# Eight-layer network on eight cores: a third buffer for C rows, one scaling in four on VectorE, selectors behind the router, a new order of steps

### What is the reference?

```python
h = layernorm(x); for both directions:
    xp = silu(causal_conv(xz[:Di]));  dt, Bm, Cm = split(xp @ W_xproj)
    delta = softplus(dt @ W_dt + b_dt);  A = -exp(A_log)      # Di = 256, N = 16
    dA  = exp(delta[..., None] * A)                            # decay
    dBx = delta[..., None] * Bm[:, :, None, :] * xp[..., None] # input
    h = dA_t * h + dBx_t;  y_t = sum_n h[:, n] * C_t[n]        # scan over 512 tokens
    y = (y + xp * D) * silu(z);  out = x + y @ W_out + b_out
...
gates = softmax(xf @ gate_w); the two largest of 8 experts are mixed   # first expert layer
```

### What does the change do?

Four things. A third buffer for rows of C lies in the place of `W_in` (so the copy for state 2 waits until both lanes are done with that weight). VectorE scales the last of the four tiles, a step ahead, and reads and writes the columns of the two halves in turn. GpSimd builds the selectors when the router's weights are there, not already when the Mamba part is mixed. The strings of `TURNS` are new for all five engines.

```diff
+SCALED_BY_VECTOR = 1
-SCANS = ("scan_start", "scan_second", "scan_even", "scan_odd", "scan_end")
+SCANS = ("scan_start", "scan_second", "scan_row0", "scan_row1", "scan_row2", "scan_end")
+C_ROWS = 3
...
 TURNS = {   # all strings replaced
...
-        CB = lambda s, n: ar(s, RING + 5120 + 512 * (n % 2), 512)
+        CB = lambda s, n: ar(s, RING + 5120 + T * (n % C_ROWS), T) if n % C_ROWS < 2 else w("W_in", T * s, T)
...
-            if n >= 2:
-                yield
-                nc.sync.wait_ge(c.sem("state_c"), c.past("state_c", 1))
-            nc.sync.dma_start(CB(s, n), rows_dram[s][1, n:n + 1, :].to_broadcast([P, T])).then_inc(c.raises(f"c_row{n % 2}", 16), 16)
+            if n == 2:
+                yield
+                for k in c.lanes():
+                    nc.sync.wait_ge(k.filled(3), k.fill_past(3, RAISES["mamba_dir"]["bank3"] - 1))
+            if n >= C_ROWS:
+                yield
+                nc.sync.wait_ge(c.sem("state_c"), c.past("state_c", C_ROWS - 1))
+            nc.sync.dma_start(CB(s, n), rows_dram[s][1, n:n + 1, :].to_broadcast([P, T])).then_inc(c.raises(f"c_row{n % C_ROWS}", 16), 16)
...
+            pe.wait_ge(c.sem("scaled_too"), c.past("scaled_too") if n else c.nth("scaled_too"))
             for t in range(NT):
                 for h in range(2):
                     last = pe.matmul(product(s)[:, h * T + t * P:h * T + (t + 1) * P], scaled(s, n, t)[:, h * P:(h + 1) * P], I,
...
-            for t in range(NT):
+            for t in range(NT - SCALED_BY_VECTOR):
                 last = a.activation(scaled(s, n, t), dx_turned(s, t), ACT.Identity, scale=rows_turned(s)[:, t, n:n + 1])
...
+        def scale_too(c, s, n):
+
+            spread = lambda ap: ap.rearrange("p (h d) -> p d h", h=2)
+            for t in range(NT - SCALED_BY_VECTOR, NT):
+                last = v.tensor_scalar(spread(scaled(s, n, t)), spread(dx_turned(s, t)), rows_turned(s)[:, t, n:n + 1], None, ALU.mult)
+            last.then_inc(c.raises("scaled_too"), 1)
+
         def scan_v(c, s, n):
+            if n == 0:
+                yield
+                for b in (0, 2, 3):
+                    v.wait_ge(c.drained(b), c.fill_past(b))
+                for k in c.lanes():
+                    v.wait_ge(k.filled(0), k.fill_past(0, RAISES["mamba_dir"]["bank0"]))
+                scale_too(c, s, n)
+            if n < NS - 1:
+                yield
+                if n:
+                    v.wait_ge(c.sem("product"), c.past("product"))
+                scale_too(c, s, n + 1)
             yield
...
-                g.wait_ge(k.sem("mixed"), k.past("mixed"))
+                g.wait_ge(k.sem("weighed"), k.past("weighed"))
             g.memset(selectors, 0.0).then_inc(setup["zeroed"], 1)
```

More of the change, by code:

```diff
@@ L106 @@
                   "rows_out": 16, "bank0": 3, "bank1": 1, "bank2": 3, "bank3": 3},
[L107 to L111, removed]
+    "scan_start": {"decay_ready": 1, "product": 1, "state": 1, "state_c": 1, "scaled": 1, "scaled_too": 2, "c_row0": 16},
+    "scan_second": {"decay_ready": 1, "product": 1, "state": 1, "state_c": 1, "scaled": 1, "scaled_too": 1, "c_row1": 16},
+    "scan_row0": {"decay_ready": 1, "product": 1, "state": 1, "state_c": 1, "summed": 1, "scaled": 1, "scaled_too": 1, "c_row0": 16},
+    "scan_row1": {"decay_ready": 1, "product": 1, "state": 1, "state_c": 1, "summed": 1, "scaled": 1, "scaled_too": 1, "c_row1": 16},
+    "scan_row2": {"decay_ready": 1, "product": 1, "state": 1, "state_c": 1, "summed": 1, "scaled": 1, "scaled_too": 1, "c_row2": 16},
+    "scan_end": {"decay_ready": 1, "product": 1, "state": 1, "state_c": 1, "summed": 1, "scaled": 1, "c_row0": 16},
     "mamba_out": {"summed": 1, "gated": 1, "bank0": 1, "bank2": 2, "bank3": 2},
@@ L153 @@
     "sync":
-        "100111010010100101011100101110010101010010101100101",
+        "111010011000110111010101010000011101001010101101001",
     "vector":
-        "011010110110002120220320023310103110110023020011111321010101010010011010101010110100100011101100001011001011101022133221"
-        "101111012131313131131312121213100020103030303100000020001321212020101000001100110100110101010111011111010101001111000010"
-        "010001101100000001100011100000011101212021202020002002102002300101000001113101301131112112111312310033203113331310031111"
@@ L159 @@
[L159 to L162, removed]
@@ L163 @@
-        "110110101110110010010001100003223232323232322322323233310011100011101101000133022333322233233223322322312200101100110010"
-        "00001111101",
-    "scalar":
[L166 to L171, removed]
@@ L172 @@
-    "tensor":
[L173 to L181, removed]
+        "001100110010110212202023103320101110001000131123112001132110010110011001100110011001011011001000110101011001100101010000"
@@ new lines @@
+        "111011000011100010111011301101111011211312111211102110202001000010320302030230120031233330333122011010201100011110001100"
+        "010111011010001110101011110000100000110111000000010000100100110111101001000000100000010010001122131131111131202012112123"
+        "120213333202322112330311331110010110110110111101101011011110010001101010100000000010111111111000101010001001100000000100"
+        "101110100110100110101101100101000100010000111011001010101010101111100001111011000110110101001010111011101001001110111100"
@@ new lines @@
+        "011000110001001010023232323232323232223233233101011001011011100001303223233223322323322233322203101010010100100000100001"
+        "111111111000000001110110111010110110100100101110010010110101001101010110011232322332323232232332323011000110100100111011"
+        "001010110101001010111011011000101101101011110101010001001000023223232323323233223323232011011000111101010001330233233333"
+        "2323332223122222220100101011001000001111101",
+    "scalar":
+        "002100001011110202032111012000030310011313102131002312112310101011011011100100001011110101011000101010001011010010100110"
+        "101231111110001101011000110010110011001001110110100100000110001010230000011011111101100101111101011011110110010000000001"
+        "101110100000100110101101001010101010111110010111000101011011000001101011000101010101021031010101010111001001010101010103"
+        "201010110020101100001301010101001101100001100001110001100100111111111010001110011001101010101010102011030101010101010110"
+        "101001101010101011010111101010101000101110011000101110100100011010101013012010101010110100101010100101031011010100112103"
+        "10120101000011000101010011101010101001111100010100011",
@@ new lines @@
+    "tensor":
+        "001010011103221232020031301313002131213232231010101101001101001100011101001101001100110011001011001010001100101101001101"
+        "000111011101100011111111100001010110001001101011001011111001010000010111001000111000001111100010000101000101001000100111"
+        "111100000000011011110101111101011011111010111111011100110101100000000000001111101010000010101100101010100100110011010101"
+        "010101110100100011000111010100111011111001011010001101011011000010101010101003012023232213301230231023101210031011001101"
+        "001101010110001101001110100010101010101010110001010110000011010001010001001110100110011001100100100001001111010000101010"
+        "101100111111011111110000011010001111110100100110011010100111000110100111010110023123223230321032130231002011013010100101"
+        "101001110010110010101001011101010101001101110100101111101100010100101011100011001010110101030100202231232130231023113021"
+        "300103121001101001011001101010011001101100001010101110100101001011010101001111001101000100101000001100110100011101010110"
+        "011001011101111101001010001001000111",
@@ L182 @@
     "gpsimd":
-        "011023110100100011010011100101011010010100110001110001011000111001101001",
+        "010123010110101011001011010010110001010100110001110001011000011101011001",
 }
@@ L189, in schedule @@
     steps = [("load", 0), ("prepare", 0), ("norm", 0), ("mamba_in", 0), ("mamba_dir", 0), ("gram", 0)]
-    steps += [(SCANS[n if n < 2 else 4 if n == NS - 1 else 2 + n % 2], n) for n in range(NS)]
+    steps += [(SCANS[n if n < 2 else -1 if n == NS - 1 else 2 + n % C_ROWS], n) for n in range(NS)]
     steps += [("mamba_out", 0), ("combine", 0)]
@@ L828, in scan_p @@
             g.wait_ge(c.sem("state"), c.nth("state"))
-            g.wait_ge(c.sem(f"c_row{n % 2}"), c.nth(f"c_row{n % 2}", 16))
+            g.wait_ge(c.sem(f"c_row{n % C_ROWS}"), c.nth(f"c_row{n % C_ROWS}", 16))
             g.tensor_tensor(BX(s, n), BX(s, n), CB(s, n).unsqueeze(1).to_broadcast([P, 2, T]), ALU.mult).then_inc(c.raises("state_c"), 1)
```

### What did one profiled run look like?

One profiled execution on the slowest core, in us unless ns is written; L12 is line 12 of the kernel. 1 busy time (PEld: TensorE's weight loads), 2 busy tenths in 40 slices (PEclk: granted clock), 3 DMA queues, 4 the chain that ended last, 5 costly groups with the idle time before them and its releaser, 6 DMA issues.

```text
span 754.0 us, 12207 instructions; the slowest of 8 cores (739.7 to 754.0 us)
## 1 busy us (share of the span) xinstructions
PE 606.2 (80%) x4234; PEld 409.1 (54%) x4234; DVE 457.4 (61%) x1459; ACT 418.1 (55%) x825; POOL 109.4 (15%) x98
## 2 busy tenths in 40 slices
PE   4758677677898889795878889998768886888996
PEld 2437666554485458574531138995544463116995
DVE  4964888837878787987796033127783389404314
ACT  3698999811473155341565946442228465895541
POOL 1201988744001000100000000001000000000000
PEclk9885999989999999997995989999989899799998
DMA  8921333500000000000000000000000000000000
GB/s 264 329 89 40 97 90 93 88 14 1 0 1 1 1 0 1 29 2 1 1 2 2 2 1 1 2 0 29 1 3 3 1 1 2 3 1 1 1 1 16
DMA packets 8372, 22.93 MB, mean 30 GB/s; under 512 B 936, under 2 KB 3384, under 8 KB 7928
## 3 DMA queue, kind: packets, MB, share of 16 engines
q1 hardware_dynamic: 6888, 10.11, 5.5%
q10 hardware_dynamic: 1424, 12.04, 5.0%
HBM read 21.60 MB, written 0.39 MB: 29 GB/s over the span
## 4 chain that ended last, share of the span: by engine, by line
PE 49%; DVE 20%; ACT 15%; issue 6%; POOL 5%; DMA 5%; ACTq 0%; DVEq 0%; SPq 0%; POOLq 0%
PE bank L2145 7%; PE bank L2132 7%; PE bank L1492 5%; POOL arena L830 5%; ACT arena L2031 4%; PE bank L1980 4%; PE bank L1224 3%; DVE arena L1856 3%; PE bank L1234 3%; DMA arena<-rows_dram 3%; PE bank L1955 2%; ACT arena L805 2%; PE bank L501 2%; DMA weights<-in_wts 2%; DVE arena L1819 2%
## 5 line engine op out<-in xcount | busy, mean ns | idle before, releaser
L462 POOL TENSOR_TENSOR small<-small,mhalf 128x2 f32<-128x2 f32 x30 | 21.4, 715 | 567.5 <-DVE small L449 567.5
L2031 ACT ACTIVATE arena<-bank 128x1024 f32<-128x1024 f32 (+3 forms) x96 | 82.5, 921 | 21.5 <-PE bank L1955 14.4
L830 POOL TENSOR_TENSOR arena<-arena 128x1024 f32<-128x1024 f32 x32 | 74.8, 2367 | 58.3 <-DVE arena L823 49.1
L823 DVE TENSOR_TENSOR_SCAN arena<-arena,bank 128x1024 f32<-128x1024 f32 x32 | 71.0, 2271 | 14.7 <-PE bank L770 11.5
L2161 ACT ACTIVATE arena<-bank,weights 128x256 f32<-128x256 f32 x128 | 54.0, 474 | 44.2 <-PE bank L2132 43.9
L2145 PEld LDWEIGHTS bank<-weights,arena 128*128 128x128 f32 x512 | 64.6, 191 | 3.4 <-issue 0.8
L2145 PE MATMUL bank<-weights,arena 128*128 128x128 f32 x512 | 65.2, 274 | 0.6 <-DVE arena L2175 0.6
L2132 PE MATMUL bank<-arena,weights 128*128 128x256 f32 x256 | 64.4, 382 | 1.4 <-ACT arena L2161 1.3
L2175 DVE SCALAR_TENSOR_TENSOR arena<-bank,arena 128x128 f32<-128x128 f32 x64 | 19.1, 346 | 73.9 <-PE bank L2145 73.7
L1492 PE MATMUL bank<-arena,weights 128*128 128x256 bf16 (+1 forms) x456 | 54.0, 268 | 9.6 <-DVE arena L1856 3.8
L770 PE MATMUL bank<-consts,arena 128*128 128x128 f32 x256 | 38.4, 302 | 21.5 <-DVE arena L823 15.8
(11 more groups left out here) (333 smaller groups left out, 1185.6 us busy)
## 6 DMA issues: line engine op xcount, KB each, us to landing
arena<-rows_dram SPq DMA_DIRECT2D x32, 256.0 KB, 4.4
weights<-in_wts ACTq DMA_DIRECT2D x1, 6612.0 KB, 35.0
consts<-in_consts ACTq DMA_DIRECT2D x1, 1256.5 KB, 16.3
weights<-in_wts ACTq DMA_DIRECT2D x1, 1032.0 KB, 13.2
arena<-in_tables SPq DMA_DIRECT2D x8, 128.0 KB, 2.2
weights<-in_wts ACTq DMA_DIRECT2D x1, 960.0 KB, 9.7
rows<-in_rows ACTq DMA_DIRECT2D x1, 896.0 KB, 37.0
weights<-in_wts ACTq DMA_DIRECT2D x1, 609.0 KB, 7.4
```

Source lines behind the costliest of these rows:

```text
L823: v.tensor_tensor_scan(ar(s, RING + 2048 + 1024 * (n % 3), 1024), ar(s, RING + 1024 * (n % 2), 1024), product(s)[:, :], 0.0, ALU.mult, ALU ...
L830: g.tensor_tensor(BX(s, n), BX(s, n), CB(s, n).unsqueeze(1).to_broadcast([P, 2, T]), ALU.mult).then_inc(c.raises("state_c"), 1)
L2031: a.activation(quad_probs(s, kt, two, n), both_banks(s, 0, n), ACT.Exp, scale=SCORE_SCALE).then_inc(c.drains(1), 1)
```

### How fast was the old version?

| | before |
|---|---|
| time, median of 3 runs | 758.53 us (757.42 to 761.65) |
| profiled execution, its own time | 755.92 us |
| its span, slowest core (all: 739.7 to 754.0) | 754.0 us |
| busy: PE, DVE, ACT, POOL | 80%, 61%, 55%, 15% |
| chain that ended last: PE, DVE, ACT, issue, POOL, DMA | 49%, 20%, 15%, 6%, 5%, 5% |
| first scan starts, last scan starts (VectorE, L823) | 67.5 us, 148.7 us |
| last scan ends | 151.0 us |
| last multiplication by C ends (GpSimd, L830) | 158.1 us |
| copies of C rows, issue to landing, min/median/max | 3.1/4.4/7.4 us |

### What happened to the run time?

Run time went up by 2.3%.

| | before | after |
|---|---|---|
| time, median (lowest to highest) | 758.53 us (756.91 to 761.65, 5 runs) | 770.95 us (769.85 to 780.23, 5 runs) |
| ratio after to before, 95% interval | | 1.0232, 1.0172 to 1.0293 |
| profiled execution, its own time | 755.92 us | 770.51 us |
| its span, slowest core (all) | 754.0 us (739.7 to 754.0) | 768.7 us (744.6 to 768.7) |

The change made the kernel slower: by 12.4 us or 1.6% in the medians of all runs, by 2.3% in the ratio, which is of the fast runs alone, those in which neither die was clearly behind the other at a lower clock. The forecast was 753.5 us (747.5 to 759.5), so the time moved to the other side. Here the clock that TensorE was granted has to be told with the times: in each of the five runs one or two pairs of neighbouring cores ended 23 to 30 us behind the fastest core, at a lower clock, and such pairs set the time.

A forecast was written before the change was run, and what follows sets the result against it. The prediction took ScalarE to pace the scan stage before and VectorE to bound it after. Gains of 1 + 3 + 1.7, near 5.5 us, less 0.5 for the memset, gave 5 us: 753.5 us, range 747.5 to 759.5.

The forecast's parts named there:

- the new order in later stages: Stages behind the scan stage: the new order of steps there was counted as nought in the sum.
- Third buffer: Scan stage's end: copies of C rows start a step earlier, taking 3 of up to 4.7 us of tail.
- Late selectors: Router: the 2.28 us memset moves behind it, no longer beside two norm scalings on VectorE; gains 1.7 us.
- The 0.5 us set aside: Behind the router: deducted from the gain because the selectors' memset now meets expert work.
- Scaling on VectorE: Scan stage: 32 scalings move from ScalarE to VectorE at 0.35 us each; 1 to 2 us of waits won at best.
- bound by VectorE: Scan stage: VectorE becomes the bound, holding 84 us against 86 us of scans and waits before.
- The way to the other side: Scan stage: interleaved scaling takes 0.6 us and slows GpSimd; VectorE holds 92 us, tail gain lost, time about 761 us.
- A chance of 0.14 for slower: Whole kernel: chances were 0.53 faster by over 0.5%, 0.33 within 0.5%, 0.14 slower.

### Why was the prediction wrong?

The prediction said 753.5 us, a gain of 5; measured were 770.95, a loss of 12.4. Its failing step was "the new order in later stages I count as nought", with no term at all for the new order inside the Mamba part; and it had no case for a lower granted clock. Below, cores at full clock are those with a mean granted clock of 0.905 or more over the run, and a slowed pair is two neighbouring cores with a mean under 0.89.

- **The main cause is the new order of steps.** On one chip, with the third row buffer and the late selectors in place and all scalings on ScalarE, the new order took 775.0 us and the old one 757.5; nothing else differs. The traces of these two kernels split the 17.5 us.
  - The Mamba part ends later whatever the clock: its last addition started at 176.7 us instead of 167.3 on a core at full clock, and at 178.8 instead of 168.0 on one of a slowed pair. Two kernels with one half of the new order each show that this belongs to its front: 166.8 us with the new rest, 176.8 with the new front.
  - Behind it, the new order gains at full clock (568.7 us to the end instead of 574.3) and loses in a slowed pair (592.6 instead of 586.8). Over all full-clock cores the new order costs 7.9 us (751.3 against 743.4).
  - The slowest core sets the time, and with the new order it was one of a slowed pair in every run: 771.4 us against 754.8 in the two profiled runs. There the lowered clock was 0.81 of full speed with the old order, and fell to 0.69 from 240 to 260 us with the new one. That this fall is what the later stages lose is likely, not shown.
- **How this makes up the 12.4 us.** On the slowest cores of the two main profiles, before and after, the last addition of the Mamba part started at nearly the same time, 177.1 and 177.9 us: the new order had used up there what the third buffer won. The 13.9 us between them lie behind it (576.9 and 590.8 us to the end), on a core granted 0.78 from 200 to 340 us where the kernel before had 0.99. As a slowed core with the old order took 586.8 us for that part, some 10 of the 13.9 us are the lowered clock and 4 the new order under it, by estimate.
- **A slowed pair is dear with either order.** With the old order, the third buffer and the late selectors, such a core took 754.8 us beside 740.7 for one at full clock in the same run. So the 6.3 us that full-clock cores had gained did not reach the time of the kernel, which stayed at 757.5 against 757.6. The kernel before had a slowed pair at its slowest core in 4 runs of 13, the changed kernel in 8 of 9. What brings a pair down stays open: the kernel before has slowed pairs too, some of them far dearer (812.2 us in its worst run), the changed kernel has them also with the scalings back on ScalarE and with the selectors early, and on another chip such pairs were rare in all the kernels run there.
- **Third buffer: said to take 3 of 4.7 us of tail off.** The mechanism was right. With it the waits for rows went from 9.2 to 0.2 us and one core's last multiplication began 6.9 us earlier (151.2 instead of 158.1) behind the very same scans. The size was too small by a misreading: 158.1 us is the start of that multiplication, not its end, so the tail behind the last scan was about 7 us and not 4.7. But before, the cores had differed (first to last multiplication 81.5 to 88.2 us), so the mean core gained less than the slowest: with the buffer alone, on another chip, full-clock cores gained 2.3 us.
- **Late selectors: said to give 1.7 us.** The two norm scalings fell from 2.34 to 0.60 us as said. Putting the selectors back early cost full-clock cores 1.2 us, which agrees but is not clear of their scatter. The 0.5 us set aside for a memset that meets expert work is not seen: beside it the operations on VectorE took the 0.47 and 0.48 us that the same ones take elsewhere. With the buffer, in the old order, both together gave full-clock cores 6.3 us, against 4.7 forecast for the two: about right, but for these cores alone.
- **Scaling on VectorE: said to cost 0.35 us each and to gain 1 us.** This term was mis-sized. The 0.35 us had no row behind it; the one row there was, 0.49 us for an operand in PSUM, was near the median of 0.47. The mean was higher (0.87 for the 28 in the scan stage's window), as six of the 32 took 2.0 to 2.6 us beside a multiplication on GpSimd that had begun just ahead. The stage was bound by VectorE, as forecast, but took 86.7 us from the first to the last scan's start instead of 81.2 (part of that is the new order: 83.2 with the scalings on ScalarE). With all scalings back on ScalarE the kernel was the same, 775.0 against 773.6 us. The way to the other side that the prediction named was a scaling of 0.6 us that slows GpSimd beside it and loses 6 us. It was near to what happened on VectorE, with most of the loss on VectorE's own side (GpSimd's median went from 2.37 to 2.41 us), but it did not decide the time.
- **The chances.** A chance of 0.14 for slower was too little for a change that replaces the order of steps of five engines. Durations of single instructions, as read from the profile before, give such an order no price, and the range should have been wider for it.

### What carries over to other kernels?

When a change rewrites the order in which every engine takes its steps, price that order on its own: run it with the rest of the change undone, before any of the parts. With eight cores look at each core's span and granted clock first; a gain of 6 us on six cores is worth nothing when a pair ends 14 us behind them, and the mean of undisturbed cores is then the sharper measure of what an edit does. Before work is moved from ScalarE to VectorE beside GpSimd, look for what the two share: here an operation of 0.47 us cost up to 2.58 when it began just behind one of GpSimd's. An order that is better at full clock can be worse at a lowered one (5.6 us won, 5.8 lost here), so a new order is to be judged on the cores that set the time.

### What did the hardware show that was not expected?

- The granted clock can settle between the two levels of 1.2 and 2.4 GHz: 0.81 of full speed in the row for 700 to 750 us with TensorE busy for all 50 of them, in the kernel with the old order up to the Mamba part's end and the new one behind. In the profiled run of the changed kernel both cores of a pair had it together (0.876 and 0.876 over the run) while the others kept 0.917 to 0.926. The Trainium skill, "TensorE: Matmul & The Clock Gate", section "Seeing it yourself", describes a peak-current limiter that takes a whole die to 13/16 once three of its cores run dense matmuls. The level agrees with 0.81. The scope differs from run to run: all four cores of a die had 0.80 or 0.81 from 220 to 300 us in the kernel with the new order up to the Mamba part's end and the old one behind, but in the changed kernel one pair was held and the other pair of the same die was not (0.876 beside 0.922 and 0.925), and before the change all eight cores had 0.98 or more there with TensorE busy for 71.10 of 80 us on core 0. The measurement decides.
- The same multiplication on GpSimd took 2.37 us with the C row in the arena, and 2.00 us with the row in the weights (medians in the old order with three buffers: 2366 and 1999 ns), where the place of that operand differs. The buffer of the states changes along with it, but in the kernel before, with the same three buffers of states and all rows in the arena, all 32 took 2.34 to 2.40 us (core 0).
- A VectorE operation of 0.47 us took up to 2.58 us when a GpSimd multiplication had begun ahead of it, six times in 32 scalings on each of the eight cores.
